# The experts stage, written out with four batches in a slot

## The chip, the cores and the metric

The kernel runs on one NeuronCore of a Trainium2 chip. TensorE (PE in the rows; PEld is its weight load) multiplies into PSUM, VectorE (DVE), ScalarE (ACT) and GpSimd (POOL) do the elementwise work, and SyncE's queue (SPq) issues the transfers. The engines run their own instruction queues and meet at semaphores. The metric is the device time of one execution in microseconds (us); lower is better.

## The reference, cut to what matters

Four layers run one after the other on x of 16 batches, 512 tokens, 128 channels, in float32: a convolution, two local-attention layers with a feed-forward, a causal attention, and a mixture of experts. The change is in the last projection of the causal attention and in the mixture, cut here to what they compute:

```python
x = x + layernorm(attn @ w_proj + b_proj)
u = layernorm(x)
s = softmax(u @ centroids.T + expert_biases)        # 16 experts
topk_vals, topk_idx = top_k(s, 2)
g = sum(one_hot(topk_idx, 16) * topk_vals, axis=-2)
xe = einsum('bsd,eod->bseo', u, Wr) + br             # all 16 experts, every token
routed = einsum('bse,bseo->bso', g, xe)
shared = (einsum('bsd,eod->bso', u, Ws) + sum(bs)) / 2
x = x + layernorm(u + routed + shared)
```

All sixteen experts are computed for all tokens and weighted with gates, of which fourteen are zero.

## The kernel before

The stage is the function `experts`, called last in `program`. A batch is four tiles of 128 tokens. `X` holds the stream and `S` the attention's output, both in SBUF for all batches. For one batch the steps are:

- **projection**: S is copied (L1597, GpSimd), transposed (L1676), copied from PSUM (L1755), multiplied by `wp` (L1685), the bias added (L1814), normalised (L123 to L158) and added to X (L1610). A layernorm is statistics (L123), aggregation (L130) and variance (L135) on VectorE, the power -1/2 on GpSimd (L139), the shift on VectorE (L151), and four activations on ScalarE (L158).
- **routing**: the sum is normalised to `u`, transposed (L1722), copied to `u_t` (L1777) and multiplied by the centroids (L1728). Twelve steps on VectorE (L1850 to L1891) and one exponential on ScalarE (L1779) make the gates.
- **experts**: one matmul gives four experts for one tile, a "fill" of one PSUM bank. Sixteen fills make a batch. Twelve go into four banks and to VectorE, which adds gate times product to `acc`, one expert at a time (L1806, 48 instructions). Four go into a fifth bank and to ScalarE, which multiplies by the gate (L1746, 16 instructions); GpSimd adds those products up (L1627, L1632). `base_ps` takes the shared experts and the biases (L1706, L1708), and needs the gates transposed (L1696).
- **output**: acc plus base (L1841), plus GpSimd's sum (L1844), normalised and added to X (L1617), then stored.

The order on each engine is the order of its calls in `slot(b, u, has)`: a slot does projection and routing of batch b, the experts of batch b-1 and the output of batch b-2. Batch b's u, transposes and scores come at the slot's end, behind the expert fills of b-1, and its gates begin the next slot's experts. Four slots are written out, then a loop of six rounds of two slots, then two more.

Of the kernel before, what the change touches and what calls it, by code (L numbers as in the profile page):

```python
# [17 lines left out]
ALU = mybir.AluOpType  # L18
# [3 lines left out]
P = 128  # L22
D = 128
# [37 lines left out]
def program(nc, x, filt, wqkv, qsc, ksc, wo, lng, lnb, w1, b1, w2, b2, wat, bat, wpr, bpr, cenT, ebias,  # L61
# [16 lines left out]
    with ExitStack() as whole:  # L78
# [87 lines left out]
        lnA, lnB, lnC = (norm_sems(steps, f"ln{c}") for c in "abc")  # L166
# [67 lines left out]
        experts(nc, sb, ps, steps, Norm, (lnA, lnB, lnC), env)  # L234


def norm_sems(steps, name):

    return NormSems(steps(name + "_var", 3), steps(name + "_rstd"), steps(name + "_shifted"))
# [1251 lines left out]
def experts(nc, sb, ps, steps, Norm, before, env):  # L1491

    NB, X, S, ident, out, NE, ready = (env[k] for k in ("NB", "X", "S", "ident", "out", "NE", "ready"))
    br, bs, NS = (env[k] for k in ("br", "bs", "NS"))
    EB = 4
    with ExitStack() as ctx:
# [6 lines left out]
        AO = [sb(f"attn_out{u}", [P, TB, D], ctx=ctx) for u in range(2)]  # L1503
# [3 lines left out]
        U = [sb(f"u{u}", [P, TB, D], ctx=ctx) for u in range(2)]  # L1507
        UT = [sb(f"u_t{u}", [P, SEQ], ctx=ctx) for u in range(2)]
        sc = sb("route", [P, TB, NE], ctx=ctx)
        se = sb("route_exp", [P, TB, NE], ctx=ctx)  # L1510
        sp_ = sb("route_p", [P, TB, NE], ctx=ctx)
        sm = sb("route_stat", [P, 3, TB], ctx=ctx)
        top = sb("top8", [P, TB, 8], ctx=ctx)
        tix = sb("top8_index", [P, TB, 8], mybir.dt.uint32, ctx=ctx)
        tif = sb("top2_index", [P, TB, 2], ctx=ctx)
        eq = sb("chosen", [P, TB, 2, NE], ctx=ctx)
        g2 = sb("gate_parts", [P, TB, 2, NE], ctx=ctx)
        gt = [sb(f"gates{u}", [P, TB, NE], ctx=ctx) for u in range(2)]
        ACC = sb("acc", [P, TB, D], ctx=ctx)
        PR = sb("products", [P, TB, EB, D], ctx=ctx)  # L1520
        H = sb("products_half", [P, TB, 2, D], ctx=ctx)
# [8 lines left out]
        ln1, ln2, ln3 = (Norm(f"eln{k}", ctx, on_act=True, after=q) for k, q in enumerate(before))  # L1530
        (w_in, init, ao, at_ps, at, po_ps, po, t_ok, x_ok, u_ok, ut_ps, ut, sc_ps, gt_ok, gtt_ps, gtt, bp_ps, fin) = (
            steps("exp_" + n) for n in ("w_in", "init", "ao", "at_ps", "at", "po_ps", "po", "t_ok", "x_ok", "u_ok",
                                        "ut_ps", "ut", "sc_ps", "gates", "gtt_ps", "gtt", "bp_ps", "fin"))
        rt, rex = steps("exp_route", 6), steps("exp_rex")
        KD = NE // EB - 1
        eps_, chain, total = steps("exp_e", 4 * KD), steps("exp_chain", 4 * KD * EB), steps("exp_total", 2)
        ea_ps, ea, pool_sum = steps("exp_ea_ps", TB), steps("exp_ea", TB), steps("exp_pool_sum", 2)
        n_ok, o_ok = steps("exp_norm"), steps("exp_out")
        shared_w = steps("exp_shared_w")
        tk = steps("exp_topk", 5)  # L1540
        stored = [steps(f"exp_stored{u}") for u in range(2)]
        OV = out.rearrange("b (t p) d -> b p t d", p=P)

        PIECES = [(p, k) for p in range(2) for k in range(KD)]

        def run(eng, slot, extra=2):
            def one(g, u, n=None):
                has = lambda k: n is None or 0 <= n - k < NB  # L1550
                slot(g * 2 + u, u, has)
            for n in range(4):
                one(n // 2, n % 2, n)
            with eng.Fori(2, NB // 2) as g:
                for u in range(2):
                    one(g, u)
            for n in range(extra):
                one(NB // 2, n, NB + n)

        with nc.Block() as block:  # L1560
            @block.sync
            def _(sp):
# [3 lines left out]

                def slot(b, u, has):
                    if has(2):
                        sp.wait_ge(o_ok.sem, o_ok.at(b - 2))
                        settle(sp, ready)  # L1570
                        sp.dma_start(OV[b - 2], OUT[u][:, :, :]).then_inc(stored[u].sem, 16)
                run(sp, slot)
                for u in range(2):
                    sp.wait_ge(stored[u].sem, 16 * (NB // 2))

# [388 lines left out]
```

## Time and profile before

| what | us |
|---|---|
| median of 3 runs | 2910.81 (2910.63 to 2914.46) |
| profiled execution | 2906.92 |
| span of its trace, first to last instruction | 2905.2 |
| the experts stage in it | from 2431 to the end |

Busy over the span: PE 2555.1, DVE 2188.3, ACT 1747.0, POOL 1310.3 us. These shares are means over stages with different limits, so only the part from 2431 us on matters here. In a timeline row the columns are start, duration, engine, line, operation, output and inputs, and in brackets how long the engine sat idle before it and what released it; x4 means that four instructions were merged into the row, whose duration then runs from the first start to the last end. The granted clock of TensorE is 1.00 at 2.4 GHz and 0.50 at 1.2 GHz.

### The profile page before, as it was taken

How to read it: one execution, taken by the hardware profiler on the slowest of the kernel's cores; microseconds unless marked ns; L12 is line 12 of the kernel's file. 1: busy time of each engine (PE TensorE's matmuls, PEld its weight loads, DVE VectorE, ACT ScalarE, POOL GpSimd, SP SyncE). 2: the span in 40 equal slices, each digit the busy share in tenths (PEclk: the TensorE clock that was granted, in tenths of full speed). 3: DMA queues.
4: the chain of work that ended last, by engine and by line, in shares of the span. 5: the costliest groups of instructions: out<-in, count | busy, mean ns of one | idle time of the engine just before them, and what ended most of it. 6: DMA issues, size and time to landing. Idle time of an engine off the chain costs nothing. (4 is left out here: it accounts for less than half of the span.)

```text
span 2905.2 us, 69005 instructions
## 1 busy us (share of the span) xinstructions
PE 2555.1 (88%) x21568; PEld 1587.8 (55%) x21568; DVE 2188.3 (75%) x5988; ACT 1747.0 (60%) x4075; POOL 1310.3 (45%) x1427
## 2 busy tenths in 40 slices
PE   5699999998998999999989656999999996888786
PEld 2366666665655666666656433455555543444443
DVE  7777778776757787777857665888888873888887
ACT  7777777775436777777744355466666664343433
POOL 6656655563216556665522443233333332333323
PEclk8899999999999999999999877899999997788888
DMA  3111111111001111111100033222222210000000
GB/s 115 31 27 29 29 29 28 27 29 32 0 7 32 29 27 28 29 29 29 28 22 0 0 93 121 60 66 66 66 65 65 65 40 1 8 12 8 11 8 15
DMA packets 66233, 102.42 MB, mean 35 GB/s; under 512 B 16404, under 2 KB 42576, under 8 KB 61392
## 3 DMA queue, kind: packets, MB, share of 16 engines
q1 hardware_dynamic: 65088, 100.73, 13.2%
q8 instruction: 37, 0.61, 0.1%
q14 instruction: 68, 0.56, 0.1%
q10 hardware_dynamic: 1040, 0.52, 0.1%
HBM read 49.58 MB, written 16.78 MB: 23 GB/s over the span
## 5 line engine op out<-in xcount | busy, mean ns | idle before, releaser
L553 POOL TENSOR_TENSOR rot_a<-rot_a,rot_b 128x512 f32<-128x512 f32 x256 | 326.2, 1274 | 452.9 <-DVE rot_b L741 452.9
L1456 DVE TENSOR_REDUCE maxima<-scores_a 128x1 f32<-128x512 f32 (+3 forms) x1024 | 430.1, 482 | 74.6 <-PE scores_a L1356 70.2
L1436 ACT ACTIVATE probs_t<-scores_b 128x1024 f32<-128x1024 f32 x256 | 261.4, 1021 | 229.5 <-PE scores_b L1403 229.4
L557 POOL TENSOR_TENSOR rnorm<-sumsq,mhalf 128x16 f32<-128x16 f32 x128 | 372.6, 2911 | 15.2
L1338 POOL TENSOR_SCALAR_AFFINE_SELECT probs_t<-probs_t 128x384 f32<-128x384 f32 (+1 forms) x512 | 195.8, 406 | 400.8 <-ACT probs_t L1438 400.8
L715 ACT ACTIVATE probs<-scores_ps,score_neg_max 128x128 f32<-128x128 f32 x1024 | 277.9, 383 | 79.0 <-DVE score_neg_max L760 79.0
L576 PE MATMUL qk_ps<-wq,ht 128*128 128x512 f32 x512 | 259.5, 630 | 10.9 <-issue 5.9
L760 DVE TENSOR_REDUCE score_neg_max<-scores_ps 128x8 f32<-128x1024 f32 x128 | 156.7, 1224 | 132.0 <-PE scores_ps L633 131.8
L1354 PE MATMUL scores_a<-k_stack,q_stack 96*128 96x512 bf16 (+3 forms) x1024 | 245.1, 311 | 8.4 <-PEq L1040 6.7
L1654 PE MATMUL experts<-w_routed,u_t 128*128 128x512 f32 x384 | 211.5, 680 | 9.6 <-DVE acc L1806 9.6
L590 PE MATMUL ring<-ident,qk_normed 128*128 128x128 f32 x1024 | 157.1, 276 | 48.1 <-ACT v L677 42.7
L1356 PE MATMUL scores_a<-mk 128*128 128x128 bf16 x1024 | 199.3, 225 | 0.0
L1403 PE MATMUL scores_b<-q_stack,k_stack 128*128 128x512 bf16 (+3 forms) x1024 | 184.4, 303 | 15.7 <-ACT probs_t L1436 12.4
L740 DVE TENSOR_TENSOR rot_a<-qk_ps,rot_scaled 128x512 f32<-128x512 f32 x256 | 176.0, 687 | 26.1 <-ACT squares L673 6.9
L590 PEld LDWEIGHTS ring<-ident,qk_normed 128*128 128x128 f32 x1024 | 117.5, 141 | 141.7 <-issue 113.2
L1806 DVE SCALAR_TENSOR_TENSOR acc<-experts,gates,acc 128x128 f32<-128x128 f32 x704 | 190.4, 341 | 1.2 <-PE experts L1654 0.8
L1369 PE MATMUL o_t_quad<-probs_t,values_quad 128*32 128x512 f32 (+3 forms) x2048 | 179.6, 447 | 4.0 <-POOL probs_t L1338 4.0
L741 DVE TENSOR_TENSOR rot_b<-qk_ps,rot_scaled 128x512 f32<-128x512 f32 x256 | 174.2, 681 | 0.0
L673 ACT ACTIVATE squares<-qk_ps 128x512 f32<-128x512 f32 x256 | 157.3, 617 | 28.1 <-PE qk_ps L576 19.4
L1746 ACT ACTIVATE products<-experts_act,gates 128x128 f32<-128x128 f32 x256 | 73.0, 368 | 158.9 <-PE experts_act L1665 158.7
L782 DVE TENSOR_TENSOR qk_normed<-rot_a,rnorm 128x1024 f32<-128x1024 f32 x128 | 155.6, 1216 | 10.8 <-POOL rot_a L553 10.8
L748 DVE TENSOR_REDUCE sumsq<-squares 128x8 f32<-128x512 f32 x256 | 162.4, 676 | 0.0
(196 smaller groups left out, 6087.4 us busy)
## 6 DMA issues: line engine op xcount, KB each, us to landing
vx<-v SPq DMA_DIRECT2D x256, 130.0 KB, 2.3
q_stack<-qk_split SPq DMA_DIRECT2D x96, 192.0 KB
k_stack<-qk_split SPq DMA_DIRECT2D x96, 192.0 KB
qk_split<-qk_parts SPq DMA_DIRECT2D x16, 768.0 KB, 3.7
out_dram<-out SPq DMA_DIRECT2D x16, 256.0 KB, 2.3
wq<-in_L_ffn_wqkv SPq DMA_DIRECT2D x3, 768.0 KB, 4.5
q_stack<-neg_max_parts SPq DMA_DIRECT2D x96, 8.0 KB, 2.3
w_routed<-in_L_ffn_Wr SPq DMA_DIRECT2D x1, 1024.0 KB, 5.5
```

The source lines that it names most:

```text
L553: pool.tensor_tensor(A1[:, io], A1[:, io], A2[:, io], ALU.add).then_inc(q["radd"].sem, 1)
L557: pool.tensor_tensor(rn[:, :], ss[:, :], mhalf[:, :], ALU.pow).then_inc(q["rn"].sem, 1)
L576: last = pe.matmul(QK[:, k * INNER:(k + 1) * INNER], HT[:, (t - 1) % TB * P:((t - 1) % TB + 1) * P], wq[:, k * INNER:(k + 1) * INNER], sta ...
L590: last = pe.transpose(R[1 - k][:, p * P:(p + 1) * P], QKN[:, k * INNER + p * P:k * INNER + (p + 1) * P], ident[:, :])
L715: last = act.activation(PP[:, j, :], SCH[:, j, :], ACT.Exp, bias=mx[:, j:j + 1])
L1338: pool.affine_select(diag, diag, [[0, n_], [1, P]], ALU.is_ge, 0.0, base=0, channel_multiplier=-1).then_inc(cut.sem, 1)
L1354: pe.matmul(o, q[0:MAXR, hh, i * P:(i + 1) * P], k[0:MAXR, hh, 0:(i + 1) * P], start=True, stop=False, skip_group_check=True)
L1356: last = pe.matmul(o[:, i * P:], mk[:, 5, :], mk[:, 3, :], start=False, stop=True, skip_group_check=True)
L1436: act.activation(PT[u][c][:, 0:1024], B[:, 0:1024], ACT.Exp).then_inc(ex.sem, 1)
L1456: last = dve.tensor_reduce(MX[g][:, hh % GH, i:i + 1], A[:, OFF[i]:OFF[i] + (i + 1) * P], AX, ALU.max)
L1654: pe.matmul(E[f % 4][:, :, :], UT[u][:, t * P:(t + 1) * P], wr[:, EB * k:EB * (k + 1), :], start=True, stop=True).then_inc(eps_.sem, 1)
L1806: dve.scalar_tensor_tensor(ACC[:, t, :], E[f % 4][:, e, :], gt[u][:, t, i:i + 1], base, ALU.mult, ALU.add).then_inc(chain.sem, 1)
```

## The change

The stage is written anew, in four parts.

- **A slot holds four batches at four steps**: b projection, c = b-1 routing, n = b-2 experts, m = b-3 output. Nineteen slots are written out, with no loop.
- **Ten fills go to VectorE and six to ScalarE** (24 products instead of 16, 40 additions instead of 48). GpSimd's sum has three adds more, in another order.
- **The identity is added to the shared weights**, so that `base_ps` already contains u. ScalarE copies it to SBUF (`base`), from where the sum on VectorE starts; the add of acc and base is gone.
- **Smaller moves**: TensorE transposes S itself, without GpSimd's copy. The shift of a layernorm goes to GpSimd, and VectorE computes the negated mean beside the variance. The routing's intermediates lie in the PSUM bank of the scores (`e_ring`) instead of SBUF. The last add of the two gates becomes a reduction.

```diff
+    PIECES = [(0, 0), (0, 1), (1, 0), (1, 1), (1, 2)]
+    BY_ACT = [(0, 2), (1, 2), (0, 3), (1, 3), (2, 3), (3, 3)]
...
+        part = lambda lo, n: R[1][:, lo:lo + TB * n].rearrange("p (t e) -> p t e", t=TB)
+        raw, sc, se, sp_ = (part(k * TB * NE, NE) for k in range(4))
+        tot, tif = part(4 * TB * NE, 1), part(4 * TB * NE + TB, 2)
...
+            return [n if 0 <= n < NB else None for n in (s, s - 1, s - 2, s - 3)]
...
+                    pool.tensor_tensor(rs[k][:, :], ve[k][:, :], mhalf[:, 0:TB], ALU.pow).then_inc(lnr[k].sem, 1)
+                    pool.wait_ge(lnr[k].sem, lnr[k].at(n, 1))
+                    pool.tensor_tensor(sh[k][:, :], rs[k][:, :], neg[k][:, :], ALU.mult).then_inc(lnr[k].sem, 1)
...
+                        pool.tensor_tensor(G[:, 2:4, :, :], PR[:, 4:6, 0:2, :], PR[:, 4:6, 2:4, :], ALU.add)\
...
+                        pool.tensor_tensor(Q[:, :, :], G[:, :, 0, :], G[:, :, 1, :], ALU.add).then_inc(psum_.sem, 1)
...
+                        pool.wait_ge(ea.sem, ea.at(n, 4))
+                        pool.tensor_tensor(H[:, :, :, :], PR[:, 0:2, :, :], PR[:, 2:4, :, :], ALU.add)\
...
+                    if there >= 0:
+                        nn, ff = divmod(there, FILLS)
+                        pe.wait_ge(chain.sem, chain.at(nn, ff // 2 * 8 + 7 + ff % 2))
...
-                            last = pe.transpose(R[0][:, t * P:(t + 1) * P], AO[u][:, t, :], ident[:, :])
+                            last = pe.transpose(R[0][:, t * P:(t + 1) * P], S[:, b * TB + t, :], ident[:, :])
...
+                    if c is not None:
+                        pe.wait_ge(gt_ok.sem, gt_ok.at(c))
...
+                    fill_act(n, 5)
+                    if c is not None:
+                        pe.wait_ge(gtt.sem, gtt.at(c))
...
+                    if c is not None:
+                        act.wait_ge(rt.sem, rt.at(c, 3))
+                        act.activation(se, sc, ACT.Exp).then_inc(rex.sem, 1)
...
+                        act.activation(BS[:, :, :], BP[:, :, :], ACT.Copy).then_inc(bs_ok.sem, 1)
...
+                dve.tensor_tensor(wss[:, :], wss[:, :], ident[:, :], ALU.add).then_inc(shared_w.sem, 1)
...
+                            base = BS[:, t, :] if i == 0 else ACC[n % 2][:, t, :]
...
+                    dve.tensor_scalar(neg[k][:, :], mv[k][:, :, 0], -1.0, None, ALU.mult)
+                    dve.tensor_scalar(ve[k][:, :], mv[k][:, :, 1], EPS, None, ALU.add).then_inc(ln[k].sem, 1)
...
+                        dve.tensor_tensor(Z[:, :, :], ACC[m % 2][:, :, :], Q[:, :, :], ALU.add).then_inc(z_ok.sem, 1)
...
+                        dve.tensor_reduce(gt[c % 2][:, :, :], g2[:, :, :, :].rearrange("p t k e -> p t e k"), AX, ALU.add)\
```

On TensorE before, from the end of one batch's fills to the transposes of the gates (`e_ring` is the PSUM pair for transposes, projection and scores; `experts` and `experts_act` are VectorE's and ScalarE's fills):

```order
L1722 MATMUL e_ring<-ident,u 128x128 x4
L1728 MATMUL e_ring<-centroids,u_t 128x16 x4
L1676 MATMUL e_ring<-ident,attn_out 128x128 x4
L1654 MATMUL experts<-w_routed,u_t 128x512 x2
L1685 MATMUL e_ring<-w_proj,attn_out_t 128x128 x4
L1654 MATMUL experts<-w_routed,u_t 128x512 x2
L1665 MATMUL experts_act<-w_routed,u_t 128x512
L1696 MATMUL e_ring<-ident,gates 16x128 x4
```

And after, on TensorE, from a slot's first fill to the scores:

```order
L1656 MATMUL experts_act<-w_routed,u_t 128x512
L1646 MATMUL experts<-w_routed,u_t 128x512 x2
L1668 MATMUL e_ring<-ident,S 128x128 x4
L1656 MATMUL experts_act<-w_routed,u_t 128x512
L1646 MATMUL experts<-w_routed,u_t 128x512 x2
L1678 MATMUL e_ring<-w_proj,attn_out_t 128x128 x4
L1686 MATMUL e_ring<-ident,u 128x128 x4
L1646 MATMUL experts<-w_routed,u_t 128x512 x2
L1697 MATMUL e_ring<-centroids,u_t 128x16 x4
```

The transposes of u and the scores moved from behind all fills to between them; they now belong to a batch whose own fills run a slot later.

On VectorE before, around the end of a batch's sum:

```order
L1806 SCALAR_TENSOR_TENSOR acc<-experts,gates,acc 128x128 x8
L151 SCALAR_TENSOR_TENSOR eln_sh<-eln_mv,eln_rs 128x4
L1806 SCALAR_TENSOR_TENSOR acc<-experts,gates,acc 128x128 x8
L1841 TENSOR_TENSOR mixture<-acc,base_ps 128x512
L1844 TENSOR_TENSOR mixture<-mixture,products_sum 128x512
L1850 TENSOR_TENSOR route<-e_ring,expert_bias 128x64
```

And after, on VectorE, the first steps of the routing of one batch amid another batch's sum:

```order
L1821 SCALAR_TENSOR_TENSOR acc<-experts,gates,acc 128x128 x2
L1842 TENSOR_SCALAR eln_neg_mean<-eln_mv 128x4
L1843 TENSOR_SCALAR eln_var<-eln_mv 128x4
L1888 TENSOR_TENSOR e_ring<-e_ring,expert_bias 128x64
L1821 SCALAR_TENSOR_TENSOR acc<-experts,gates,acc 128x128 x2
L1893 TENSOR_REDUCE route_max<-e_ring 128x4
L1895 TENSOR_TENSOR e_ring<-e_ring,route_max 128x64
L1821 SCALAR_TENSOR_TENSOR acc<-experts,gates,acc 128x128 x4
L1899 TENSOR_REDUCE e_ring<-e_ring 128x4
```

Where the routing followed the finished sum, additions of another batch now stand between its steps.

## Rows read from the trace of the kernel before

**Rows 1.** Busy time by stretch: length, then PE, PEld, DVE, ACT, POOL (instructions), clock, DMA

```profile
2437.00:2905.00 468.00, 364.63 (x1206) 206.33 (x1204) 375.14 (x1648) 177.76 (x511) 156.48 (x127) 0.83 0.03 10
2457.11:2877.99 420.88, 343.34 (x1139) 194.63 (x1138) 352.03 (x1545) 164.94 (x475) 145.38 (x118) 0.84 0.03 9
```

**Rows 2.** Timeline, from the normalised u of one batch to its gates

```profile
2640.69 1.65 ACT L158 ACTIVATE u<-X,eln_sh,eln_rs 128x128 f32 x4 [2.67 <-DVE eln_sh L151]
...
2645.85 0.23 DVE L1850 TENSOR_TENSOR route<-e_ring,expert_bias 128x64 f32<-128x64 f32 x1 [1.78 <-PE e_ring L1728]
...
2647.63 0.21 DVE L1866 TENSOR_REDUCE route_stat<-route_exp 128x4 f32<-128x64 f32 x1
...
2650.59 0.23 DVE L1891 TENSOR_TENSOR gates<-gate_parts 128x64 f32<-128x64 f32 x1
```

**Rows 3.** Waits from 2457 to 2878 us: total us, times, longest

```profile
DVE route L1850 <- PE e_ring L1728: 26.6, 15, 2.1
...
DVE proj L1814 <- issue: 13.9, 5, 2.9
```

**Rows 4.** Groups by line in the stage: count, busy us, mean ns, idle before

```profile
L151 DVE SCALAR_TENSOR_TENSOR eln_sh<-eln_mv,eln_rs 128x4 f32<-128x4 f32 x48 | 29.2, 607 | 3.6 <-POOL eln_rs L139 3.6
...
L1632 POOL TENSOR_TENSOR products_sum<-products_half 128x512 f32<-128x512 f32 x16 | 20.3, 1271 | 1.3
...
L1844 DVE TENSOR_TENSOR mixture<-mixture,products_sum 128x512 f32<-128x512 f32 x16 | 11.1, 692 | 1.3 <-POOL products_sum L1632 0.6
...
L1860 DVE TENSOR_TENSOR route<-route,route_stat 128x64 f32<-128x64 f32 x16 | 3.6, 225 | 0.6
...
L1850 DVE TENSOR_TENSOR route<-e_ring,expert_bias 128x64 f32<-128x64 f32 x16 | 3.6, 225 | 32.1 <-PE e_ring L1728 32.1
```

**Rows 5.** VectorE's timeline, a layernorm's statistics and the additions behind it

```profile
2666.10 0.86 DVE L123 BATCH_NORM_STATS2 eln_st<-X 128x6 f32 x4
...
2667.71 2.16 DVE L1806 SCALAR_TENSOR_TENSOR acc<-experts,gates,acc 128x128 f32<-128x128 f32 x8
```

**Rows 6.** Timeline, a shift on VectorE beside a sum on GpSimd

```profile
2669.04 2.34 POOL L1627 TENSOR_TENSOR products_half<-products 128x1024 f32<-128x1024 f32 x1 [0.18 <-POOL eln_rs L139]
...
2669.79 1.61 DVE L151 SCALAR_TENSOR_TENSOR eln_sh<-eln_mv,eln_rs 128x4 f32<-128x4 f32 x1
```

**Rows 7.** TensorE's timeline, in the stage and once in the local attention

```profile
702.57 0.66 PE L596 MATMUL o_ps<-ident,o_normed 128*128 128x128 f32 x4 [1.04 <-DVE o_normed L774]
...
2656.13 3.58 PE L1654 MATMUL experts<-w_routed,u_t 128*128 128x512 f32 x4 [2.30 <-DVE acc L1806]
...
2660.50 0.38 PE L1706 MATMUL base_ps<-biases,gates_t 128*128 128x128 f32 x2
...
2662.29 1.88 PE L1654 MATMUL experts<-w_routed,u_t 128*128 128x512 f32 x4
2664.01 1.02 PE L1665 MATMUL experts_act<-w_routed,u_t 128*128 128x512 f32 x2
```

**Rows 8.** Groups by line on GpSimd: the power of a layernorm, a shift elsewhere

```profile
L139 POOL TENSOR_TENSOR eln_rs<-eln_ve,mhalf 128x4 f32<-128x4 f32 x48 | 48.7, 1014 | 230.6 <-DVE eln_ve L135 230.6
...
L1075 POOL TENSOR_TENSOR cin_sh<-cin_rs,cin_neg_mean 128x4 f32<-128x4 f32 x4 | 0.8, 200 | 0.3
```

**Rows 9.** Timeline: the stage's first gates, and its last add

```profile
2456.89 0.22 DVE L1891 TENSOR_TENSOR gates<-gate_parts 128x64 f32<-128x64 f32 x1
...
2900.73 1.26 POOL L1617 TENSOR_TENSOR out<-X,out_normed 128x512 f32<-128x512 f32 x1 [2.07 <-issue]
```

**Rows 10.** Negated mean and variance in the causal attention: timeline, then one line's min/median/max

```profile
1759.88 0.17 DVE L1199 TENSOR_SCALAR cin_neg_mean<-cin_mv 128x8 f32<-128x8 f32 x1
1759.96 0.16 DVE L1200 TENSOR_SCALAR cin_var<-cin_mv 128x8 f32<-128x8 f32 x1
...
L1199 DVE TENSOR_SCALAR cin_neg_mean<-cin_mv x18: 170/172/3489, 1647.1 to 1795.2; 128x8 f32<-128x8 f32 x14, 128x4 f32<-128x4 f32 x4
```

**Rows 11.** ScalarE's timeline, the products of one fill

```profile
2665.07 1.14 ACT L1746 ACTIVATE products<-experts_act,gates 128x128 f32<-128x128 f32 x4 [0.17 <-PE experts_act L1665]
```

More of the change, by code:

```diff
@@ L1529, in experts @@
         EA = ps("experts_act", [P, EB, D], ctx)
[L1530 to L1534, printed above, removed]
@@ new lines, in experts @@
+        (w_in, init, at_ps, at, po_ps, po, t_ok, x_ok, u_ok, ut_ps, ut, sc_ps, gt_ok, gtt_ps, gtt, bp_ps, bs_ok, rex, z_ok,
+         n_ok, o_ok) = (
+            steps("exp_" + n) for n in ("w_in", "init", "at_ps", "at", "po_ps", "po", "t_ok", "x_ok", "u_ok", "ut_ps",
+                                        "ut", "sc_ps", "gates", "gtt_ps", "gtt", "bp_ps", "base", "rex", "mixed", "norm", "out"))
+        ln = [steps(f"eln{k}_var", 3) for k in range(3)]
+        lnr = [steps(f"eln{k}_shift", 2) for k in range(3)]
@@ L1539, in experts @@
+        rt, tk = steps("exp_route", 6), steps("exp_topk", 5)
+        eps_, chain = steps("exp_e", FILLS), steps("exp_chain", FILLS * EB)
+        ea_ps, ea, psum_ = steps("exp_ea_ps", FA), steps("exp_ea", FA), steps("exp_pool_sum", 4)
         shared_w = steps("exp_shared_w")
-        tk = steps("exp_topk", 5)
         stored = [steps(f"exp_stored{u}") for u in range(2)]
         OV = out.rearrange("b (t p) d -> b p t d", p=P)
[L1546 to L1558, printed above, removed]
+        SLOTS = range(NB + 3)
@@ L1565, in _ @@
                     sp.dma_start(dst, src).then_inc(w_in.sem, 16)
[L1567 to L1572, printed above, removed]
+                for m in range(NB):
+                    sp.wait_ge(o_ok.sem, o_ok.at(m))
+                    sp.dma_start(OV[m], OUT[m % 2][:, :, :]).then_inc(stored[m % 2].sem, 16)
                 for u in range(2):
@@ L1724, in slot, with products @@
-                    if has(0):
-                        pe.wait_ge(ut.sem, ut.at(b))
-                        pe.wait_ge(po.sem, po.at(b))
-                        for t in range(TB):
-                            last = pe.matmul(R[1][:, t * NE:(t + 1) * NE], UT[u][:, t * P:(t + 1) * P], cen[:, :],
-                                             start=True, stop=True)
-                        last.then_inc(sc_ps.sem, 1)
-                run(pe, slot, 1)
             @block.scalar
             def _(act):
-                def products(n, u, has, t):
-                    if not has(1):
+                def products(n, f):
+                    if n is None:
```

495 lines of the change are left out of this document (263 added, 232 removed).

## The prediction, made before the changed kernel was run

> **What bounds the kernel now.** Only the experts stage changes, so I read its part alone. First the busy times by stretch [rows 1]: in the stretch from the first batch's gates to the sixteenth's, 420.88 us, VectorE is busy 352.03 and TensorE 343.34. Fifteen batches pass in it, so a batch takes 28.06 us and VectorE works 23.47 of them. Neither engine is full, so the question is which waits lie in the chain. The timeline from u to the gates [rows 2] shows it: the last normalisation of a batch starts at 2640.69, its scores reach VectorE only at 2645.85, after VectorE sat idle for 1.78, and the gates are done at 2650.82. The transposes, copy and scores of a batch run behind all fills of the batch before, so nothing covers them. The waits by cause [rows 3] give 26.6 us for these scores, 15 times, and 13.9 us of issue at the projection, 5 times, where the loop turns. A third loss counts as busy: the shift of a layernorm takes 29.2 us for 48 instructions [rows 4], because one of a batch's three starts while GpSimd runs its long sum and ends with it, 1.61 us instead of about 0.15 [rows 6].
>
> **What VectorE has left to do.** An addition costs 2.16/8, 0.27 us; a layernorm from its first statistics to the next instruction 2667.71 - 2666.10, 1.61 us, of which some 0.2 is waiting between dependent steps that now has other work in it where additions are put in between [rows 5]. The negated mean adds 0.08, the distance of two such instructions where both exist [rows 10]. From the exponential's sum to the gates' end it is 2650.82 - 2647.63, 3.2 us [rows 2]; with the reduction in place of an add I take 3.3. A batch's VectorE work is then 40 additions 10.8, two full adds of 0.69 [rows 4] 1.4, one layernorm 1.7 and two at 1.5, three first routing steps of about 0.23 [rows 4] 0.7, and 3.3: 20.9 us. Against 23.47 that is eight additions (2.2) and one add (0.7) less, minus the blocked shift (1.5).
>
> **What binds after the change.** The order of the code closes one loop through two engines, from the gates of one batch to the gates of the next. TensorE's part: transposes of the gates 0.5 (four cost 0.66 at full clock, with 0.13 of tail), a ScalarE fill 0.86, the base products 2662.29 - 2660.50, 1.8, a ScalarE fill 0.86, two fills 1.72, transposes of S 0.5, a ScalarE fill 0.86, two fills 1.72 [rows 7], some 0.2 of handing over: 9.1 us until the fourth fill is there. VectorE meanwhile has 21 additions and a layernorm, 7.3, and waits 1.8. VectorE's part from there: 19 or 20 additions 5.4, the two full adds 1.4, two layernorms 3.0, routing 0.7 and 3.3: 13.8. The loop is 22.9 us, against 28.06. I take this value; the bounds are VectorE without any wait, 21.1, and 25.5 if ScalarE's queue is late (below).
>
> **The sum.** First gates at 2457.1 as now [rows 9]: GpSimd's copy is gone from the front, the shift on GpSimd costs 0.20 [rows 8] against 0.15, the negated mean 0.08; 0 taken, -0.7 to +0.5 possible. First interval without an output (no full add, no layernorm) 22.9 - 2.2 = 20.7, plus 3.5 because TensorE is at 1.2 GHz there, where two fills cost 3.58 instead of 1.88 [rows 7] (0 to 9): 24.2. Thirteen full intervals, 297.7. The last without a projection, 20.7. Then the last batch alone: 8.6 to its fourth fill, 31 additions 8.3, an output's add and layernorm 2.2, 19.1; then GpSimd's two sums 2 x 1.27 and handing over [rows 4], 2.8; the add 0.7, the layernorm 1.7, power and shift 1.5 [rows 8], four activations 1.65 [rows 2], GpSimd's add 1.27, and 3.2 from that add's end at 2901.99 to the span's end at 2905.2 [rows 9], together 32.1. Sum 2457.1 + 24.2 + 297.7 + 20.7 + 32.1 = 2831.8 us of span. Executions are 1.7 longer than the span, and the median of the runs lies 3.9 above the profiled one: **2838 us**.
>
> **Edits that I cost at nothing.** The products that ScalarE gains are 8 x 0.28 [rows 11] for a batch; its whole batch is six groups of 1.14, three normalisations of 1.65 and some small copies, about 14.5 of 22.9. GpSimd's three more adds are 3.8 at most; its batch is one long sum 2.34 [rows 6], five adds of 1.27 and three times power and shift 1.2, some 12.3, hidden. If either cover goes, the price is in the rivals. The waits added to GpSimd (for statistics) have only GpSimd's own sums behind them, which are due a slot later. The two fills fewer are nothing: TensorE still makes sixteen.
>
> **A rule about PSUM.** The routing now reads and writes PSUM. The two routing steps that read the scores from PSUM and from SBUF cost the same, 225 ns for 64 elements [rows 4]; no row has VectorE write PSUM, so I take 0 and bound it by another 0.07 a step, the distance of two small steps [rows 10]. The Trainium skill, "VectorE: DVE Perf Modes", section on the TRN2 errata, gives a PSUM source 120 fixed cycles and an SBUF source 58, at 0.96 GHz; by it some 15 steps would be 65 ns longer each, an estimate of 1.0 us a batch. By that rule the time is the second rival's; by the rows it is the sum above.
>
> **Rivals.**
> - **TensorE's clock falls at the turn (slower side).** The 9.1 us of TensorE work behind the gates are in the loop. After a gap of 2.30 two fills took 3.58, half speed; after one of 1.04 transposes took 0.66, full speed [rows 7]. Laid out with these durations, TensorE waits three times for about 1 us in a slot, all before the turn: for the projection's add ahead of the scores, for ScalarE's fourth products ahead of its fifth fill, and for the gates. If these merge and the whole turn runs at 1.2 GHz, the loop is 32.0 and the time 2838 + 15 x 9.1, 2975. Slower than before it is from 5.2 us of loss a slot on, 57% of the turn at half clock. A part, 1 to 4 us, gives 2853 to 2898. Against it: TensorE has 20 us of work in 22.9.
> - **Routing steps in PSUM cost more.** 1.0 us a batch, loop 23.9: 2853.
> - **ScalarE is late.** On its queue the exponential stands behind the third group of products and an output's normalisation. Its fill can start only behind the scores of c, which wait for the projection's add on VectorE. From that add: scores 1.3, fill 1.0, products 1.14, normalisation 1.65, exponential 0.3 and handing over, 5.6; VectorE has 6.0 us of work there. Each us more is a us a slot. With 1.1 to 2.6 late the loop is 24 to 25.5 and the time 2855 to 2877.
> - **VectorE is blocked by GpSimd again.** Two tensor_scalar steps stand in each layernorm, and one such step took 3.49 us elsewhere [rows 10]. If one pair in a slot falls into GpSimd's long sum, 1.5 us as in [rows 6]: 2861. By my order of things GpSimd has finished its sums 2 us before the first pair, and waits at the other two. The Trainium skill, "SBUF — State Buffer", section "Who interferes with whom", names tensor_scalar among the VectorE steps that can contend with GpSimd, the later one blocking fully; the row of 1.61 agrees for the shift.
> - **Nothing comes of it.** If the written-out code brings issue waits like the loop's 2.8 us, in every slot and on top of a late ScalarE, the loop is 28 and the time about 2910. The four written-out slots of before show none.
>
> **How the numbers follow.** Forecast, 2820 to 2852 (loop 21.6 to 24): 0.49. ScalarE late 0.16, PSUM 0.12, blocked VectorE 0.08, part of the clock 0.08, nothing 0.02, slower by the clock 0.05. The range has to take the forecast down to VectorE without any wait (2838 - 13 x 1.8 = 2815), the PSUM, ScalarE and GpSimd cases whole, and leaves most of the clock out: 2815 to 2878. What a measurement can tell from no change is 0.2%, 5.8 us. Faster by more 0.92, within it 0.03, slower 0.05.
>
> **What would show it.** In the changed kernel's trace: gates 22.9 us apart; VectorE without a wait for scores, with short waits for its second to fourth fill behind the statistics of X; no shift or tensor_scalar above 0.3 us; granted clock of the stage above 0.95 instead of 0.84; ScalarE's exponential done before VectorE asks. I am wrong if the clock stays at 0.84, if VectorE waits for the exponential or for the base at the head of a slot, or if the gates' last steps are longer than 3.4 us.

## The result, and the profile after

The changed kernel takes **2812.99 us** (median of 4 runs, 2809.48 to 2814.08) against 2911.48 in the same runs for the kernel before: a ratio of 0.9658, 95% interval 0.9641 to 0.9675. The forecast was 2838 with a range from 2815 to 2878, so the time lies 25 us under the one and 2 us under the other. The profiled execution took 2813.6, its span 2811.8.

Busy times by stretch answer [rows 1]; the columns are the same. The first stretch goes from the first batch's gates to the sixteenth's, the second is one slot of it.

```profile
2462.34:2777.46 315.12, 290.31 (x1126) 156.74 (x1126) 276.33 (x1378) 199.28 (x602) 175.97 (x171) 0.99 0.04 13
2652.75:2673.82 21.07, 19.38 (x76) 10.43 (x76) 18.84 (x96) 13.59 (x43) 12.35 (x13) 1.00 0.04 13
```

420.88 us have become 315.12, a batch 21.01 instead of 28.06, and behind the first interval thirteen in a row are 21.07 to 21.09. TensorE is busy 19.38 us of a slot at a clock of 1.00, where it was 0.84 [rows 1]; VectorE 18.84 instead of 23.47. VectorE's timeline of that slot shows where the two meet:

```profile
2652.46 0.29 DVE L1924 TENSOR_REDUCE gates<-gate_parts 128x64 f32<-128x128 f32 x1
...
2657.90 0.35 DVE L1821 SCALAR_TENSOR_TENSOR acc<-experts,gates,base 128x128 f32<-128x128 f32 x1 [0.58 <-PE experts L1646]
2658.76 0.35 DVE L1821 SCALAR_TENSOR_TENSOR acc<-experts,gates,base 128x128 f32<-128x128 f32 x1 [0.51 <-PE experts L1646]
...
2661.77 0.87 DVE L1821 SCALAR_TENSOR_TENSOR acc<-experts,gates,acc 128x128 f32<-128x128 f32 x3 [0.51 <-PE experts L1646]
2662.55 0.68 DVE L1861 TENSOR_TENSOR mixture<-acc,products_sum 128x512 f32<-128x512 f32 x1
2663.15 1.12 DVE L1821 SCALAR_TENSOR_TENSOR acc<-experts,gates,acc 128x128 f32<-128x128 f32 x4
...
2669.59 0.23 DVE L1895 TENSOR_TENSOR e_ring<-e_ring,route_max 128x64 f32<-128x64 f32 x1
...
2673.55 0.29 DVE L1924 TENSOR_REDUCE gates<-gate_parts 128x64 f32<-128x128 f32 x1
```

The gates end at 2652.75. The fourth fill's addition starts at 2661.77, 9.02 us later: that is TensorE's turn. The next gates end at 2673.82 (the row's rounding makes it 2673.84), 12.05 us later: VectorE's part. In the turn VectorE waits four times for a fill, 1.85 us together (three of the four are shown), and nowhere else in the slot. The list of its waits over the stage (total us, times, longest) answers [rows 3]:

```profile
DVE acc L1821 <- PE experts L1646: 37.9, 64, 5.8
DVE e_ring L1888 <- PE e_ring L1697: 4.7, 1, 4.7
...
DVE e_ring L1899 <- ACT e_ring L1774: 0.5, 2, 0.3
```

Of the 26.6 us for scores one wait of 4.7 is left, in the first slot; the loop's issue waits are gone, and ScalarE's exponential (L1774) is on time in all but two slots.

### The profile page after: what moved, and what is told of

It reads as the page before. It is cut to its first block and busy times, and to the rows that moved or that the text cites. A ratio compares the mean times of both kernels' runs of the same rounds, so it can differ in the third digit from the quotient of the medians.

```text
span 2811.8 us, 67770 instructions
## 1 busy us (share of the span) xinstructions
PE 2507.7 (89%) x21568; PEld 1553.1 (55%) x21568; DVE 2118.3 (75%) x5845; ACT 1788.9 (64%) x4219; POOL 1352.6 (48%) x1491
## 3 DMA queue, kind: packets, MB, share of 16 engines
q1 hardware_dynamic: 65088, 100.73, 13.8%
## 5 line engine op out<-in xcount | busy, mean ns | idle before, releaser
L1821 DVE SCALAR_TENSOR_TENSOR acc<-experts,gates,acc 128x128 f32<-128x128 f32 x576 | 160.2, 342 | 13.8 <-PE experts L1646 13.6
L694 ACT ACTIVATE probs_t<-ring 128x512 f32<-128x512 f32 x256 | 139.1, 594 | 35.5 <-PE ring L612 35.5
L1397 PEld LDWEIGHTS scores_b<-q_stack,k_stack 128*128 128x128 bf16 x1024 | 84.7, 98 | 136.0 <-ACT probs_t L1432 38.1
```

What stands on the lines that cost most here:

```text
L1397: last = pe.matmul(o, k[0:FULL, hh, j * P:(j + 1) * P], q[0:FULL, hh, j * P:], start=True, stop=True)
```

## The experiments

The theory tested first: **a loop through two engines.** A slot is TensorE's turn and then VectorE's part, one after the other, so a microsecond in either is a microsecond a slot. Rivals: VectorE's work alone is the bound, or ScalarE or GpSimd is. The sizes to be explained: VectorE's part was forecast at 13.8 and is 12.05; the PSUM place of the routing was forecast to bring nothing. "Interval" below is the steady distance from one batch's gates to the next, read from the ends of the gate rows (L1924, or L1891 before, under each kernel's own line numbers).

| kernel | median us | ratio to before (95%) | interval us |
|---|---|---|---|
| changed | 2812.99 | 0.9658 (0.9641 to 0.9675) | 21.07 |
| turn_longer | 2829.06 | 0.972 (0.9702 to 0.9737) | 21.93 |
| fills_early | 2802.43 | 0.963 (0.9613 to 0.9647) | 20.22 |
| turn_short | 2800.67 | 0.9625 (0.9609 to 0.9641) | 20.08 |
| turn_short2 | 2798.92 | 0.9612 (0.9596 to 0.9628) | 20.00 |
| chained | 2837.98 | 0.9751 (0.9733 to 0.9769) | 22.05 to 23.42 |
| act_four | 2844.33 | 0.977 (0.9754 to 0.9786) | 22.29, then 23.96 |
| route_sbuf | 2857.71 | 0.9827 (0.9808 to 0.9845) | 23.50, three times 24.8 to 25.0 |
| tif_sbuf | 2835.91 | 0.9739 (0.9722 to 0.9755) | 22.55 |
| prob_sbuf | 2825.03 | 0.97 (0.9684 to 0.9716) | 22.02 |
| before_written | 2900.37 | 0.996 (0.9946 to 0.9974) | 27.31 |
| before_shift | 2873.22 | 0.9871 (0.9855 to 0.9888) | 23.7 to 28.1 |
| before_both | 2853.18 | 0.9821 (0.9775 to 0.9867) | 23.91 |

### The turn, longer and shorter

```diff
# turn_longer
+                    if f == 0:
+                        pe.matmul(EA[:, :, :], UT[n % 2][:, t * P:(t + 1) * P], wr[:, EB * k:EB * (k + 1), :],
+                                  start=True, stop=True)
                     pe.matmul(EA[:, :, :], ...
# fills_early
-                    fill_act(n, 0)
                     fill(n, 0)
                     fill(n, 1)
+                    fill_act(n, 0)
...
-                    fill_act(n, 1)
                     fill(n, 2)
                     fill(n, 3)
+                    fill_act(n, 1)
```

> Changed kernel with the matmul of ScalarE's first expert fill issued twice (the second writes the same sums again; nothing of the result changes). That puts one more 128x512 fill, 0.86 us by its starts, between the gates and the fourth fill of VectorE. Loop theory (a slot is TensorE's turn of 9.02 us and then VectorE's 12.05 us, one after the other): the interval from gates to gates goes from 21.07 to 21.9 us and the time rises by 15 x 0.86 = 13 us, to about 2826. Rival (VectorE's own work alone is the bound, and its 1.85 us of waits for fills are slack that something else would fill): interval unchanged, time within 3 us of 2813. Other rival (ScalarE's first products, behind it, set the pace): more than 0.86 us a slot, over 15 us.

> Changed kernel with TensorE's first fills in another order: VectorE's fills 0 and 1 go ahead of ScalarE's first fill, and VectorE's fills 2 and 3 ahead of ScalarE's second; the work is the same. Loop theory: the fourth fill is ready 0.86 us earlier, VectorE's waits for fills in a slot shrink from 1.85 to about 1.0 us, the interval from gates to gates goes from 21.07 to 20.2 us, the time falls by 13 us to about 2800. Rival (VectorE alone): the interval stays at 21.07 and the time within 3 us of 2813. Rival (ScalarE, whose first products and with them the normalisation u start later, takes over): the interval stays or grows and TensorE waits at the transposes of u.

One fill more in the turn made the interval 0.86 us longer, and one fill taken out of the turn made it 0.85 shorter: 21.93 and 20.22 around 21.07, in all thirteen slots between the first and the last. Over the fifteen intervals that is +12.8 and -11.4 us (the times say +16 and -11; the stages ahead of this one end some us apart between executions, and the first gates came at 2466.01 and 2464.59 instead of 2462.34). The loop holds at this size in both directions, and VectorE's work alone, ScalarE and GpSimd are excluded as the bound. The next run went on in the same direction:

```diff
# turn_short: on TensorE, then on ScalarE
-                    fill_act(n, 0)
                     fill(n, 0)
...
-                    fill_act(n, 1)
                     fill(n, 2)
                     fill(n, 3)
+                    fill_act(n, 0)
...
+                    fill_act(n, 1)
                     fill(n, 4)
...
-                    products(n, 0)
...
-                    products(n, 1)
+                    products(n, 0)
...
+                    products(n, 1)
                     products(n, 2)
# turn_short2: beside that, on TensorE and on VectorE
-                    fill_act(n, 4)
                     fill(n, 9)
+                    fill_act(n, 4)
...
-                    gated(n, 1, 0, 1)
+                    gated(n, 1, 0, 1, 2)
...
-                    gated(n, 1, 2, 3)
+                    gated(n, 1, 3)
```

> Changed kernel with TensorE's turn cut further than in the run with VectorE's fills 0 to 3 put first only in part: after the gates' base sums come VectorE's fills 0 and 1, the transposes of S, fills 2 and 3, and only then ScalarE's first fill (its second comes behind the transposes of u); ScalarE does attn_out_t and u before its first products. The work is the same. Loop theory: VectorE's 1.85 us of waits for fills fall to about 0.5, the interval from gates to gates goes from 21.07 to about 19.7 us (TensorE's busy 19.38 us in a slot is the next bound), the time falls by 15 x 1.3 = 20 us to about 2793. Rival (VectorE alone): unchanged within 3 us. Rival (ScalarE's later products or TensorE's gaps take over): between, 2800 to 2810, with the new wait at ScalarE's products or at TensorE's scores.

> The kernel of the run turn_short (interval from gates to gates 20.08 us, VectorE idle 0.61 before the mixture, for GpSimd's sum, and 0.32 for its second fill, TensorE idle 0.46 for ScalarE's products ahead of its fifth fill and 0.24 for the gates) with two more moves: VectorE's mixture stands two additions later, and TensorE's last fill for VectorE goes ahead of ScalarE's fifth. The work is the same. Loop theory at its end, TensorE full: busy 19.38 plus the 0.24 at the gates, an interval of 19.6 us, 15 x 0.45 = 7 us less than turn_short, about 2793. Rival (the one wait that goes is replaced by a longer wait for the gates): unchanged at 20.1 and within 3 us of 2801.

Timelines, turn_short first:

```profile
2650.26 1.26 POOL L1602 TENSOR_TENSOR products_sum<-products_half 128x512 f32<-128x512 f32 x1
...
2651.61 0.69 DVE L1861 TENSOR_TENSOR mixture<-acc,products_sum 128x512 f32<-128x512 f32 x1 [0.61 <-DVE acc L1821]
...
2660.74 1.12 PE L1656 MATMUL experts_act<-w_routed,u_t 128*128 128x512 f32 x2 [0.46 <-ACT products L1738]
```

Then turn_short2:

```profile
2661.54 0.60 PE L1710 MATMUL e_ring<-ident,gates 128*16 128x128 f32 x4 [0.96 <-DVE gates L1924]
```

In turn_short the waits for fills fell to one of 0.32, but 0.61 came up before the mixture: the additions end at 2650.99, and GpSimd's sum ends at 2651.52, 0.09 ahead of the mixture (the row puts the wait down to VectorE's own last addition). So the interval is 20.08 and not 19.7. In turn_short2 both waits are gone, the mixture's and TensorE's 0.46 for ScalarE's products, and in their place TensorE waits 0.96 for the gates instead of 0.24 and VectorE twice for a fill, 0.33 each. The interval is 20.00, the rival's, against 19.6 by mine. TensorE's and VectorE's waits now follow each other around the loop; taking one away moves it to the other. With 2798.92 turn_short2 is the shortest of all here, 0.5% under the changed kernel, and cannot be told from turn_short by its time.

### Steps in a row, and fills taken from ScalarE

```diff
# chained
-                    gated(n, 1, 2, 3)
-                    if m is not None:
                         dve.wait_ge(z_ok.sem, z_ok.at(m))
                         stats(2, m, lambda t: Z[:, t, :])
+                        moments(2, m)
+                        variance(2, m)
+                    gated(n, 1, 2, 3)
...
# act_four
-    PIECES = [(0, 0), (0, 1), (1, 0), (1, 1), (1, 2)]
+    PIECES = [(0, 0), (0, 1), (1, 0), (1, 1), (1, 2), (0, 2)]
-    BY_ACT = [(0, 2), (1, 2), (0, 3), (1, 3), (2, 3), (3, 3)]
+    BY_ACT = [(0, 3), (1, 3), (2, 3), (3, 3)]
...
```

> Changed kernel with VectorE's dependent steps (the two layer norms on the path and the routing's first steps) in unbroken rows, and the additions that stood between them put before or behind; the work is the same. Spacing theory (a step that needs the result just before it waits for that result to be written, while a step with an addition in between pays only its start-to-start distance): the path part of VectorE grows by 0.3 us for each layer norm and by 0.2 to 0.3 for the routing, 0.8 to 0.9 us a slot, so the interval goes from 21.07 to about 21.9 and the time to about 2826. Rival (each step costs its own time wherever it stands): interval and time unchanged within 3 us. TensorE's scores, which wait for the projection's addition, are also moved a little earlier or later by this order, at most 0.3 us a slot either way.

> Changed kernel with four of the sixteen expert fills given to ScalarE instead of six: VectorE has twelve, with eight more additions in a slot, ScalarE has eight products fewer, and GpSimd one sum fewer and its first sum longer. Loop theory: the eight more additions of 0.257 us all stand behind the gates beside TensorE's turn; VectorE's busy time of 18.84 us rises by 2.06 to 20.9, more than its 1.85 us of waits, so that VectorE itself becomes the bound: the interval goes from 21.07 to 22.0 to 23.1 us, 14 to 31 us more time. Rival (VectorE's waits in the turn can't be filled, because the additions come late in the slot): the full 2.06, 31 us. Rival (the share of fills doesn't matter while the turn bounds): within 5 us of 2813.

Two slots of chained by stretch, at full and at lower clock:

```profile
2483.83:2505.88 22.05, 19.38 (x76) 10.43 (x76) 19.58 (x96) 13.60 (x42) 12.18 (x13) 1.00 0.04 13
...
2551.34:2574.49 23.15, 20.90 (x76) 11.03 (x76) 19.76 (x95) 13.17 (x40) 12.04 (x13) 0.93 0.04 12
```

And its timelines, VectorE's steps and then TensorE's scores and fills:

```profile
2653.43 0.68 DVE L1861 TENSOR_TENSOR mixture<-acc,products_sum 128x512 f32<-128x512 f32 x1
2654.15 0.87 DVE L1829 BATCH_NORM_STATS2 eln_st<-mixture 128x6 f32<-128x128 f32 x4
2655.05 0.38 DVE L1837 BATCH_NORM_AGGREGATE eln_mv<-eln_st 128x2 f32<-128x6 f32 x4
2655.46 0.17 DVE L1842 TENSOR_SCALAR eln_neg_mean<-eln_mv 128x4 f32<-128x4 f32 x1
...
2657.48 1.11 PE L1697 MATMUL e_ring<-centroids,u_t 128*128 128x16 f32 x8 [1.82 <-DVE proj L1871]
2658.43 2.06 PE L1656 MATMUL experts_act<-w_routed,u_t 128*128 128x512 f32 x2
```

In the first full slot, at a clock of 1.00, the interval is 22.05, 0.98 more for the same work: the spacing theory said 0.8 to 0.9. The steps show it (here in a later slot, within 0.01 the same): from the mixture to the next step 0.72 us instead of 0.60, statistics 0.90 instead of 0.78, aggregation 0.41 instead of 0.28 (the next steps of the changed kernel start at 2663.15, 2664.97 and 2665.84). The rest, which I had not expected, is the clock. The unbroken row makes the projection's add later, TensorE waits 1.82 for it instead of 1.01, and in nine of the thirteen slots between the first and the last some of the matmuls behind that run at half speed (2.06 for one fill instead of 1.10): clock 0.93, interval 22.97 to 23.42. In the other four, of 22.05 to 22.49, the same wait of 1.82 or 1.83 was followed by full speed, at a clock of 1.00; what decides between them these runs don't show.

act_four repeats both: 22.29 with VectorE busy 20.82 at clock 1.00 in the seven slots behind the first, inside the forecast, and 23.96 at clock 0.93 in the six after those, with this at TensorE:

```profile
2643.20 0.60 PE L1701 MATMUL e_ring<-ident,gates 128*16 128x128 f32 x4 [1.82 <-DVE gates L1914]
2643.97 2.87 PE L1638 MATMUL experts<-w_routed,u_t 128*128 128x512 f32 x4 [0.17 <-DVE acc L1811]
```

The two fills of the second row took 1.98 us in the slot before, behind the same wait of 1.82. This is a part of the prediction's rival "TensorE's clock falls at the turn", at 1.7 us a slot. The changed kernel, with no regular gap above 1.01, stays at 1.00 in its steady slots. At full clock the two fills that the change gave to ScalarE are worth 1.2 us a slot.

### The routing's place

```diff
# route_sbuf
-        raw, sc, se, sp_ = (part(k * TB * NE, NE) for k in range(4))
-        tot, tif = part(4 * TB * NE, 1), part(4 * TB * NE + TB, 2)
+        raw = part(0, NE)
+        sc, se, sp_ = (sb(f"route{k}", [P, TB, NE], ctx=ctx)[:, :, :] for k in range(3))
+        tot, tif = (sb(f"route_{k}", [P, TB, k], ctx=ctx)[:, :, :] for k in (1, 2))
# tif_sbuf
-        tot, tif = part(4 * TB * NE, 1), part(4 * TB * NE + TB, 2)
+        tot = part(4 * TB * NE, 1)
+        tif = sb("top_float", [P, TB, 2], ctx=ctx)[:, :, :]
# prob_sbuf
-        raw, sc, se, sp_ = (part(k * TB * NE, NE) for k in range(4))
+        raw, sc, se = (part(k * TB * NE, NE) for k in range(3))
+        sp_ = sb("route_p", [P, TB, NE], ctx=ctx)[:, :, :]
```

> Changed kernel with the routing's steps after the scores (biased scores, exponentials, probabilities, sums, top indices as float) in SBUF again, as in the kernel before, and not in PSUM. Blocking theory (two-input steps of VectorE on SBUF stand still while GpSimd runs its long sum of 2.35 us, as the shift did for 1.61 us in the kernel before): the step that falls beside the sum is held by up to 1.5 us, the interval from gates to gates grows by 0.7 to 1.5 us, and the time by 10 to 22 us. Rival (these small steps are not held; PSUM as the place of the routing brings nothing): interval unchanged within 0.2 us, time within 3 us of 2813. The steps' own durations (225 to 232 ns in PSUM) are expected to stay within 20 ns in either case.

> Changed kernel with one routing tile in SBUF instead of PSUM: the top indices as float, which a cast writes (one input) and the comparison with the counting row reads (then two SBUF inputs). In the run with all routing tiles in SBUF the cast took 1.19 us instead of 0.17 and ended 0.04 us behind GpSimd's long sum. If a cast from SBUF to SBUF is itself held until GpSimd's instruction ends: it starts 0.7 us after the sum's start, lasts about 1.6 us, and the interval goes from 21.07 to 22.4 to 22.6, 20 to 23 us more time; the comparison falls behind the sum's end and stays at 0.29. Rival (only steps with two SBUF inputs are held; the cast was long for another reason): the cast stays at 0.17 and the comparison is held instead, to the same end of the sum, so the interval is nearly the same but the row differs. Rival (neither is held): 2813 within 3 us.

> Changed kernel with one routing tile in SBUF instead of PSUM: the probabilities. The product that writes them reads exponentials from PSUM and the reciprocals from SBUF (one SBUF input); max8 and the index steps read them alone; the last product reads them and the chosen positions, two SBUF inputs. If two SBUF inputs are what is held: the first product stays at 0.23, and only the last product is held, from about 1.26 us after the start of GpSimd's long sum to its end, 1.1 us instead of 0.29: interval 21.9, 12 to 13 us more time. Rival (any VectorE step that reads SBUF is held while GpSimd works): max8 and the index steps grow too, over 1.5 us a slot. Rival (none): 2813 within 3 us.

GpSimd's and VectorE's timelines of route_sbuf:

```profile
2670.46 1.26 POOL L1612 TENSOR_TENSOR out<-X,out_normed 128x512 f32<-128x512 f32 x1 [0.41 <-POOL eln_shift L1589]
2671.80 2.35 POOL L1617 TENSOR_TENSOR products_pair<-products 128x1024 f32<-128x1024 f32 x1
2674.24 1.40 POOL L1623 TENSOR_TENSOR X<-X,proj_normed 128x512 f32<-128x512 f32 x1
```

```profile
2670.61 0.21 DVE L1900 TENSOR_REDUCE route<-route 128x4 f32<-128x64 f32 x1
...
2671.07 0.74 DVE L1904 TENSOR_TENSOR route<-route,route_inv 128x64 f32<-128x64 f32 x1
...
2673.00 1.19 DVE L1914 CAST route<-top_index 128x8 f32<-128x8 uint32 x1
2674.22 0.29 DVE L1916 TENSOR_TENSOR chosen<-iota,route 128x128 f32<-128x128 f32 x1
2674.55 1.23 DVE L1919 TENSOR_TENSOR gate_parts<-chosen,route 128x128 f32<-128x128 f32 x1
```

The same place in the changed kernel, where these steps have one operand, or the cast its output, in PSUM (the product L1903 takes 0.23 there, beside GpSimd's add):

```profile
2671.96 2.35 POOL L1616 TENSOR_TENSOR products_pair<-products 128x1024 f32<-128x1024 f32 x1
...
2672.70 0.17 DVE L1913 CAST e_ring<-top_index 128x8 f32<-128x8 uint32 x1
...
2673.22 0.29 DVE L1918 TENSOR_TENSOR gate_parts<-chosen,e_ring 128x128 f32<-128x128 f32 x1
```

Three steps are longer than in the changed kernel, by 0.51, 1.02 and 0.94 us, together 2.47, which is the growth of the interval, 2.43. Each of them starts inside an instruction of GpSimd and ends 0.04 to 0.14 us behind that instruction's end. The reduction, the reciprocal and max8 beside the same instructions keep their time. The comparison `chosen` starts 0.02 before GpSimd's add, keeps its time, and it is the add that takes 1.40 instead of 1.27: the one that comes second pays, though the add does not wait for the whole 0.27 that `chosen` still runs. The place was worth 45 us, more than any other part of the change that was tested alone and twice the upper end of what I expected of it here, because three steps are held and not one. Some 4 of the 45 are the three slots of 24.8 to 25.0, in which TensorE's transposes of the gates ran at half speed. The other two runs take the steps apart:

```profile
2660.83 2.34 POOL L1617 TENSOR_TENSOR products_pair<-products 128x1024 f32<-128x1024 f32 x1
2661.57 1.64 DVE L1914 CAST top_float<-top_index 128x8 f32<-128x8 uint32 x1
```

```profile
2655.00 1.27 POOL L1612 TENSOR_TENSOR out<-X,out_normed 128x512 f32<-128x512 f32 x1 [0.41 <-POOL eln_shift L1589]
...
2655.62 0.22 DVE L1904 TENSOR_TENSOR route_p<-e_ring,route_inv 128x64 f32<-128x64 f32 x1
...
2656.34 2.35 POOL L1617 TENSOR_TENSOR products_pair<-products 128x1024 f32<-128x1024 f32 x1
...
2657.57 1.27 DVE L1919 TENSOR_TENSOR gate_parts<-chosen,route_p 128x128 f32<-128x128 f32 x1
```

A cast from SBUF to SBUF is held by itself (first fence, tif_sbuf, 1.64 us to 0.04 behind the sum's end), and a product is held with two SBUF inputs but not with one (second fence, prob_sbuf: 1.27 beside the long sum, and 0.22 for the product that reads PSUM and SBUF, in the middle of GpSimd's add). The intervals, 22.55 and 22.02, were expected at 22.4 to 22.6 and at 21.9.

The Trainium skill, "SBUF — State Buffer", section "Who interferes with whom", says that a VectorE step with two SBUF inputs contends with GpSimd reads, that casts can, that a reduction on trn2 doesn't, and that issue order decides who blocks. All four agree with these rows, within two limits. The wait is not always whole: GpSimd's add above is longer by 0.13 us and not by 0.27. And not every GpSimd instruction that reads SBUF holds VectorE: in the kernel before, the product of two SBUF inputs behind the reciprocal (L1870, 2648.09, 0.23 us) runs inside GpSimd's power (L139, 2647.81, 1.02 us, 128x4) and keeps its time. The other page named in the prediction, "VectorE: DVE Perf Modes", would have made the PSUM steps 65 ns longer: L1895 takes 232 ns in PSUM in the changed kernel, and the same step in SBUF 225 in route_sbuf (L1896), so the price is 7 ns.

### Two parts put into the kernel before

```diff
# before_written
-            for n in range(4):
+            for n in range(NB + extra):
                 one(n // 2, n % 2, n)
-            with eng.Fori(2, NB // 2) as g:
-                for u in range(2):
-                    one(g, u)
...
# before_shift
+                dve.tensor_scalar(self.neg[:, :], self.mv[:, :, 0], -1.0, None, ALU.mult)
...
+                pool.wait_ge(self.rstd.sem, self.rstd.at(n))
+                pool.tensor_tensor(self.sh[:, :], self.rs[:, :], self.neg[:, :], ALU.mult).then_inc(self.shifted.sem, 1)
```

> Kernel before with its loop over the batches written out and nothing else changed. If the loop's own part in the time is what the trace of before names as issue waits (13.9 us at VectorE's proj in 5 places, and the loop's turns on the other engines): 10 to 20 us faster, 2891 to 2901. If that part is hidden beside TensorE's half clock: within 5 us of 2911. If code read for the longer program costs something: up to 10 us slower.

> Kernel before with the shift of its three layer norms computed on GpSimd right behind the power (a product with the negated mean, which VectorE makes), and nothing else changed. The shift of VectorE stood still for 1.61 us beside GpSimd's sum of 2.34 us. If that blocking lay on the path: 1.5 to 2.3 us for each of the 15 batches, 23 to 35 us faster, 2876 to 2889. If it was slack beside TensorE's turn at half clock: within 5 us of 2911. The added negation costs 0.08 to 0.17 us, three times a batch.

> Kernel before with both parts of the earlier runs: the loop over the batches written out (alone 10 us faster, 2900) and the shift of the layer norms on GpSimd (alone 37 us faster, 2873). If the parts lie in different places of the chain: 47 us together, about 2863, and the 50 us that are left to the changed kernel's 2813 belong to the order of the four batches in a slot and to the share of fills. If the loop's cost was hidden by the same stall: 2871 to 2875. The stage's granted clock, 0.84 before, is expected to stay under 0.95.

VectorE's waits from the first batch's gates to the sixteenth's, as in [rows 3], of before_written:

```profile
DVE route L1845 <- PE e_ring L1723: 27.2, 15, 1.8
```

and of before_shift:

```profile
DVE proj L1829 <- issue: 14.0, 5, 2.9
...
DVE route L1865 <- PE e_ring L1743: 1.8, 3, 0.6
```

Writing out removed the issue waits and 10 us, and left the wait for scores whole. The shift's move, alone, removed 37 us, a little more than expected, and with them nearly the whole wait for scores: of 26.6 us [rows 3] 1.8 are left, while the issue waits stayed. Together the two give 2853.18 (three runs from 2851.66 to 2853.63 and one of 2876.53, hence the wide interval), 59 us less than before. That is 12 more than the two gains added, and faster than either case that was expected. The granted clock from the first gates to the sixteenth is 0.93, under 0.95 as expected.

The interval is 23.91 against 27.31 with the loop alone written out, 3.40 less. One slot of before_written, from the statistics of X to the scores:

```profile
2637.51 0.86 DVE L123 BATCH_NORM_STATS2 eln_st<-X 128x6 f32<-128x128 f32 x4
...
2641.09 1.68 DVE L151 SCALAR_TENSOR_TENSOR eln_sh<-eln_mv,eln_rs 128x4 f32<-128x4 f32 x1
2642.80 1.65 ACT L158 ACTIVATE u<-X,eln_sh,eln_rs 128x128 f32<-128x128 f32 x4 [2.54 <-DVE eln_sh L151]
2644.50 1.11 PE L1717 MATMUL e_ring<-ident,u 128*128 128x128 f32 x4 [3.70 <-ACT u L158]
...
2646.30 1.89 PE L1723 MATMUL e_ring<-centroids,u_t 128*128 128x16 f32 x8 [0.69 <-ACT u_t L1772]
```

And one of before_both:

```profile
2643.42 0.86 DVE L123 BATCH_NORM_STATS2 eln_st<-X 128x6 f32<-128x128 f32 x4
...
2646.56 1.65 ACT L158 ACTIVATE u<-X,eln_sh,eln_rs 128x128 f32<-128x128 f32 x4 [0.38 <-POOL eln_sh L1539]
2648.26 0.66 PE L1732 MATMUL e_ring<-ident,u 128*128 128x128 f32 x4 [1.54 <-ACT u L158]
...
2649.60 1.07 PE L1738 MATMUL e_ring<-centroids,u_t 128*128 128x16 f32 x8 [0.69 <-ACT u_t L1787]
```

From the start of the statistics to the start of u it takes 5.29 us with the shift on VectorE, where it stands behind eight additions and then beside GpSimd's sum, and 3.14 with the shift on GpSimd. TensorE waits 3.70 for u in the one slot and 1.54 in the other; behind the longer wait the transposes and scores run at half speed (1.11 and 1.89), behind the shorter one at full speed (0.66 and 1.07). So the scores end 10.68 us behind the start of the statistics in the one and 7.25 in the other, 3.43 less, about what the interval lost. The two losses that the prediction read as separate, the scores' wait of 1.78 [rows 2] and the shift's 1.61 [rows 6], are one chain: the late shift makes u late, and TensorE at half clock makes the scores later still. The remaining 40 us to the changed kernel were not taken apart. By elimination they belong to the slot's order, the share of fills, the identity and the smaller moves.

## Why the prediction was right, and where it was wrong

- **The loop: right**, in its structure and in TensorE's part, 9.02 us by the trace against 9.1. It was tested from both sides, to 0.01 us.
- **VectorE's part: the step that failed**, 12.05 us measured against 13.8 in the sum. I had added instructions by their own duration, or by distances from a trace in which each step waits for the one before. Where additions stand in between, a step costs its start-to-start distance. A layernorm is 0.78 + 0.28 + 0.14 = 1.20 instead of 1.5, twice; a full add 0.60 instead of 0.7, twice; nineteen additions at 0.257 are 4.9 instead of 5.4; the first routing steps 0.52 instead of 0.7; from the sum to the gates 3.06 instead of 3.3. That is 1.7 of the 1.75, or 8% of a slot. chained puts the rows together again and gets 0.98 back. Thirteen intervals at 1.83 less are 23.8 us. The prediction could have seen it: it set its 20.9 us of VectorE work for a batch beside the measured 23.47 less 2.2, 0.7 and 1.5, and that is 19.1. The measured busy time is 18.84.
- **The wait for scores: its cause was misread.** The prediction put it down to the order of the code, so that "nothing covers" the transposes and scores. before_shift keeps that order, and 24.8 of the 26.6 us are gone with the shift. The new order was not needed for this part of the gain.
- **First and last interval**: 21.81 and 19.31 against 24.2 and 20.7. Together 3.8 us less. Without an output a slot would be about 19.3, as the last one is without a projection, so the half clock that I charged to the first with 3.5 us took about 2.5 (an estimate; the granted clock of the first interval is 0.88).
- **The tail** was 34.3 against 32.1. The last batch has no other batch beside it, and its fills and ScalarE's products alternate:

```profile
2794.61 1.12 PE L1656 MATMUL experts_act<-w_routed,u_t 128*128 128x512 f32 x2 [1.77 <-ACT products L1738]
...
2802.11 0.69 DVE L1861 TENSOR_TENSOR mixture<-acc,products_sum 128x512 f32<-128x512 f32 x1 [3.58 <-issue]
```

The 3.58 ends with GpSimd's last sum, which runs from 2800.76 for 1.26 us; the row names no releaser.

- **The way to the first gates: right.** It takes 25.83 us from the stage's first GpSimd instruction (2436.51) to the gates, 25.85 before. The stage starts 5.2 us later in this execution, from the unchanged stages ahead; and the 3.9 us that I put between the profiled execution and the median did not recur (2813.6 against 2812.99). Summed up: +5.2 - 23.8 - 3.8 + 2.2 is -20.2 of span, against -20.0 measured, and -3.9 and -0.6 for the median, against 25 in all. (The terms of the prediction add up to 9.0 for the turn, 31.9 for the tail and 2837.4 in all, where it has 9.1, 32.1 and 2838.) The later start is chance: without it the forecast would have been further off.
- **The rivals.** PSUM costs 7 ns a step. ScalarE is late for VectorE's exponential twice, by 0.5 us together. No VectorE step is blocked, but for a reason that I hadn't seen: I weighed PSUM for its price, and it is what keeps the routing clear of GpSimd's long sum, beside which the new order puts it. The kernel before could leave the routing in SBUF, since GpSimd had nothing long to do there. GpSimd has two adds a batch more than before, five of 1.27 us instead of three, and not three more; no term changes by it. The clock rival did not come, and chained and act_four show that it was near: behind waits of 1.82 instead of 1.01 half clock came in most slots of the one and in the later slots of the other.
- **The range** was too narrow on the fast side. Its end, 2815, was VectorE "without any wait" at 21.1 us, worked out with the same long steps; an interval less its waits is 21.07 - 1.85, 19.2. The loop came to the same 21.1 by another way.

## What to carry to other kernels

Sum up an engine's part by distances from start to start in the order that the code will have, not by durations: here a dependent step cost 0.12 to 0.13 us more when nothing stood between. Set the sum beside the measured busy time, changed by what the edit adds and takes away, and find the reason where the two differ. When a slot is a loop through two engines, find the stretch in which the second waits for the first, and move everything else out of it: two calls moved gave 0.85 us a slot here. Before small two-input steps or casts of VectorE are put beside long GpSimd sums, put one operand (of a cast, its output) into PSUM, or expect each to last until the sum ends.

## What was not expected of the hardware

A cast of eight numbers a partition took 1.64 us instead of 0.17 beside a GpSimd sum, and in the opposite order the GpSimd add was the longer one, by 0.13. In chained TensorE at half clock came after a wait of 1.82 us in most slots and not in others; in route_sbuf the same wait of 2.61 was followed by both, as these two rows of TensorE's timeline show (1.02 and 0.60 for the same four transposes):

```profile
2676.16 1.02 PE L1711 MATMUL e_ring<-ident,gates 128*16 128x128 f32 x4 [2.61 <-DVE gates L1925]
...
2701.12 0.60 PE L1711 MATMUL e_ring<-ident,gates 128*16 128x128 f32 x4 [2.61 <-DVE gates L1925]
```
